# LSTM step: the cell state and its tanh in spent PSUM columns

### Which function is being tuned?

```python
xW = jnp.einsum('ntd,dk->ntk', x, Wx) + b
def step(carry, xw_t):
    prev_h, prev_c = carry
    a = xw_t + prev_h @ Wh
    i = sigmoid(a[:, :H]); f = sigmoid(a[:, H:2*H]); o = sigmoid(a[:, 2*H:3*H])
    g = jnp.tanh(a[:, 3*H:])
    next_c = f * prev_c + i * g
    next_h = o * jnp.tanh(next_c)
    return ((next_h, next_c), next_h)
```

### What does the change do?

The cell is formed twice: first in the first 16 of the step's 64 gate columns in PSUM, which the gates activation has read, then in SBUF for the next step. ScalarE reads the first and writes the tanh into the next 16 of those columns; both multiplications that form the state read it there. VectorE waits for the kept cell before the next step's products, and TensorE waits for `hidden` besides `h_hi` before its next products.

```diff
-        tanh_c = sb("tanh_c", [P, B], F32)
+        def spent(t):
+            slot = (t % BANK_STEPS) * GATES * B
+            return bank[(t // BANK_STEPS) % 2][:, slot:slot + GATES * B]
...
                 ac.wait_ge(cell, t + 1)
-                A.activation(tanh_c[:, :], gates_sb[:, nxt, GATES * B:], ACT.Tanh, scale=0.5).then_inc(tanh_done, 1)
+                A.activation(spent(t)[:, B:2 * B], spent(t)[:, 0:B], ACT.Tanh, scale=0.5).then_inc(tanh_done, 1)
...
                 pe.wait_ge(hidden_hi, t)
+                pe.wait_ge(hidden_f, t)
                 products_of(wh_hi, h_hi)
...
+                if t > 0:
+                    v.wait_ge(cell_kept, t)
                 v.wait_ge(gates_done, t + 1)
...
+                V.scalar_tensor_tensor(out=spent(t)[:, 0:B], in0=prod[:, B:2 * B], scalar=0.5, in1=prod[:, 0:B],
+                                       op0=ALU.mult, op1=ALU.add).then_inc(cell, 1)
                 V.scalar_tensor_tensor(out=G[:, nxt, 4 * B:5 * B], in0=prod[:, B:2 * B], scalar=0.5, in1=prod[:, 0:B],
-                                       op0=ALU.mult, op1=ALU.add).then_inc(cell, 1)
+                                       op0=ALU.mult, op1=ALU.add).then_inc(cell_kept, 1)
...
-                V.tensor_tensor(h_hi[:, now, :], o_scaled[:, :], tanh_c[:, :], ALU.mult).then_inc(hidden_hi, 1)
+                V.tensor_tensor(h_hi[:, now, :], o_scaled[:, :], spent(t)[:, B:2 * B], ALU.mult).then_inc(hidden_hi, 1)
                 hs = hidden[:, t * B:(t + 1) * B]
-                V.tensor_tensor(hs, o_scaled[:, :], tanh_c[:, :], ALU.mult).then_inc(hidden_f, 1)
+                V.tensor_tensor(hs, o_scaled[:, :], spent(t)[:, B:2 * B], ALU.mult).then_inc(hidden_f, 1)
```

More of the change, by code:

```diff
@@ L297, in adaln_attention_lstm_ffn @@
         cell = sem("cell")
+        cell_kept = sem("cell_kept")
         o_ready = sem("o_ready")
```

### Where does the old version spend its time?

The page is one execution under the profiler, slowest core; times in us unless marked ns, Lnnn a source line. Parts: engine busy times, 40 slices in busy tenths (PEclk is TensorE's granted clock), DMA queues, the critical chain, the costliest instruction groups (busy, mean ns, idle before and its releaser), DMA issues.

```text
span 347.2 us, 9251 instructions
## 1 busy us (share of the span) xinstructions
PE 282.5 (81%) x3510; PEld 176.0 (51%) x3510; DVE 230.8 (66%) x1077; ACT 179.4 (52%) x560; POOL 71.8 (21%) x95
## 2 busy tenths in 40 slices
PE   6949959898989889799979899987887877866243
PEld 2526725685757557667655666654444444321010
DVE  4885894658677776566577677655566565556866
ACT  7523964645464776555653664554225223239670
POOL 2732237800001009600010000001000000005624
PEclk9985996769596875555696765799899899987855
DMA  5500000000000000000000000000000000000003
GB/s 120 156 1 2 4 2 0 2 3 4 2 4 2 0 2 3 2 3 2 3 2 0 3 2 3 2 3 2 0 3 2 1 3 2 0 2 1 0 0 121
DMA packets 3772, 4.04 MB, mean 12 GB/s; under 512 B 1168, under 2 KB 2448, under 8 KB 3728
## 3 DMA queue, kind: packets, MB, share of 16 engines
q1 hardware_dynamic: 3360, 3.28, 3.3%
q10 hardware_dynamic: 368, 0.16, 0.2%
HBM read 2.40 MB, written 1.05 MB: 10 GB/s over the span
## 4 chain that ended last, share of the span: by engine, by line
PE 47%; DVE 26%; ACT 15%; issue 6%; POOL 4%; DMA 1%; ACTq 0%; DVEq 0%; POOLq 0%
PE bank L1343 13%; ACT tanh_c L963 5%; PE bank L1407 4%; DVE prod L1846 4%; ACT gates_sb L958 4%; POOL qk_r L529 4%; DVE h_hi L1854 4%; DVE gates_sb L1849 4%; PE bank L1245 4%; PE bank L1164 3%; PE bank L1252 3%; PE bank L1027 2%; PE bank L1187 2%; DVE neg_max L1632 2%; PE bank L1236 2%
## 5 line engine op out<-in xcount | busy, mean ns | idle before, releaser
L958 ACT ACTIVATE gates_sb<-bank 128x64 f32<-128x64 f32 x128 | 28.5, 223 | 73.7 <-PE bank L1343 71.6
L1343 PEld LDWEIGHTS bank<-h_hi,wh_hi 128*128 128x128 f16 x508 | 25.2, 103 | 73.8 <-DVE h_hi L1854 66.1
L1846 DVE SCALAR_TENSOR_TENSOR prod<-gates_sb 128x32 f32<-128x32 f32 x128 | 24.7, 193 | 46.7 <-ACT gates_sb L958 44.4
L1407 PE MATMUL bank<-ident_b,zero_w 128*128 128x512 bf16 x171 | 55.5, 423 | 0.0
L1343 PE MATMUL bank<-h_hi,wh_hi 128*128 128x16 f16 x508 | 34.4, 177 | 25.6 <-DVE h_hi L1854 24.7
L963 ACT ACTIVATE tanh_c<-gates_sb 128x16 f32<-128x16 f32 x128 | 27.6, 216 | 40.3 <-DVE gates_sb L1849 37.2
L1854 DVE TENSOR_TENSOR h_hi<-o_scaled,tanh_c 128x16 f16<-128x16 f32 x128 | 22.5, 176 | 25.3 <-ACT tanh_c L963 25.2
L1343 PE MATMUL bank<-h_lo,wh_hi 128*128 128x16 f16 x508 | 32.7, 174 | 0.1
L759 ACT ACTIVATE probs<-bank,gain_max 128x512 f32<-128x512 f32 (+1 forms) x44 | 29.4, 675 | 5.3 <-PE bank L1119 5.0
L1245 PE MATMUL bank<-x1T,wx_sb 128*128 128x128 f32 x128 | 31.7, 362 | 0.0
L1343 PE MATMUL bank<-h_hi,wh_lo 128*128 128x16 f16 x508 | 31.6, 172 | 0.0
(11 more groups left out here) (245 smaller groups left out, 524.8 us busy)
## 6 DMA issues: line engine op xcount, KB each, us to landing
xT_sb<-xT SPq DMA_DIRECT2D x4, 256.0 KB, 4.6
outT<-probs SPq DMA_DIRECT2D x4, 256.0 KB, 2.8
wh_sb<-Wh SPq DMA_DIRECT2D x1, 256.0 KB, 2.8
wx_sb<-Wx SPq DMA_DIRECT2D x1, 256.0 KB, 4.8
ffn_nat<-w_down SPq DMA_DIRECT2D x1, 176.0 KB, 3.0
ffn_nat<-w_gate SPq DMA_DIRECT2D x1, 128.0 KB, 3.4
ffn_nat<-w_up SPq DMA_DIRECT2D x1, 128.0 KB, 3.1
w_nat<-w_qkv ACTq DMA_DIRECT2D x1, 64.0 KB, 2.0
```

Source lines behind the costliest of these rows:

```text
L958: A.activation(gates_sb[:, now, 0:GATES * B], bank[(t // BANK_STEPS) % 2][:, slot:slot + GATES * B], ACT.Tanh, scale=scale).then_inc(gates ...
L1343: ins = E.matmul(bank[dst][:, col:col + B], w[:, g * P:(g + 1) * P], h[:, part, :], start=False, stop=True, skip_group_check=True)
L1407: E.matmul(bank[1 - ((t + 1) // BANK_STEPS) % 2][:, :], zero_w[:, :], ident_b[:, :].unsqueeze(1).broadcast_to([P, 4, P]), start=False, sto ...
L1846: V.scalar_tensor_tensor(out=prod[:, :], in0=G[:, now, 0:2 * B], scalar=1.0, in1=G[:, now, 3 * B:5 * B], op0=ALU.add, op1=ALU.mult).then_i ...
```

### How long did it take before?

| what | value |
|---|---|
| median of 3 runs | 346.61 us (346.26 to 347.09) |
| the profiled execution: its time / its span | 348.99 us / 347.2 us |
| mean granted TensorE clock in it | 0.775 |
| busy: PE, DVE, ACT | 81%, 66%, 52% of the span |
| chain that ended last, by engine | PE 47%, DVE 26%, ACT 15%, issue 6% |
| of it `tanh_c` L963 / `prod` L1846 / `h_hi` L1854 / `gates_sb` L1849 | 5% / 4% / 4% / 4% |
| ScalarE, gates (L958, 64 columns from PSUM) x128 | mean 223 ns |
| ScalarE, tanh of the cell (L963, 16 columns) x128 | mean 216 ns |
| VectorE, cell L1849 / `h_hi` L1854 / `hidden` L1856 x128 | mean 175 / 176 / 168 ns |
| first and last gates activation (L958) | 61.4 us, 308.4 us |
| granted clock, 110 to 150 us / 190 to 230 / 230 to 270 / 270 to 312 | 0.63 / 0.70 / 0.95 / 0.95 |

### What was predicted before the run?

In about 75 of 128 LSTM steps the loop itself was taken to bind, in the others TensorE; 0.04 us net in 75 steps gives 3.0 us, so 343.6 us, range 339.8 to 349.0.

### What happened to the run time?

The edit cost 4.2% of the run time.

The changed kernel takes 360.88 us (median of 10 executions, 357.33 to 364.37), the kernel before 346.53 us in the executions taken beside it (median of 10). The ratio is 1.0415, with a 95% interval of 1.0351 to 1.0479: slower by 14 us. Medians are of all executions; ratios leave out those over 1.5% above the fastest of their kernel.

A forecast was written before the change was run, and what follows sets the result against it.

The forecast's parts named there:

- the loop of products, gates, cell, tanh and state binds in about 75 steps: LSTM recurrence: h_hi's 4% of the span, 13.9 us at 176 ns each, is about 79 steps; 75 counted.
- The tanh was to gain 40 ns: Tanh in each binding step: 40 ns off for reading PSUM, perhaps 10 to 20 more for writing it.
- VectorE's read of PSUM: VectorE reading PSUM for h_hi: 16-column operation 174 ns from PSUM against 175 from SBUF, so no change.
- its write: VectorE writing the cell into PSUM: no row has such a write, taken at zero.
- The prediction's strongest case for a slower kernel: VectorE PSUM accesses 0.06 us dearer each on cell write and state reads: 352.6 us whole, about 349 partly hidden; slower 0.24.
- The wait for `hidden`: Products waiting for hidden: first group starts near 276.17 instead of 276.09, h_hi groups still clear before h_lo; at most 0.01 us.
- The gain was capped near 0.06 us: Second cell operation delays the scaled output gate about 0.1 us, still ending about with the tanh; gain capped near 0.06 us.
- 0.04 was forecast: Net gain in each binding step of the recurrence: 0.04 us, over 75 steps 3.0 us.

### Why was the prediction wrong?

It was wrong in direction: 343.6 us with a range of 339.8 to 349.0 was forecast, 360.88 us came.

The main cause is the order of two waits, and the prediction had no term for it. Turning the two new pairs of waits round, with every access and every dependency kept, took the changed kernel from 360.9 us to 345.0 us, and its undisturbed LSTM step from 1.88 to 1.75 us (the kernel before: 346.6 us and 1.76 us). Where two waits stand before one operation, the one written last is an instruction of its own ahead of it in this program. When it is also the last to be satisfied, the operation starts about 0.10 us after the release instead of 0.03 (VectorE), or 0.11 instead of 0.05 (TensorE's weight load). The change put the loop's own releases in that place twice a step: the gates behind the wait for the kept cell on VectorE, and `hidden` behind `h_hi` on TensorE. The sum of the single effects closes: a second wait for `hidden` alone took the step of the kernel before from 1.76 to 1.83 us, a long satisfied wait ahead of the gates' alone from 1.76 to 1.83 us too, and the change with its waits turned to 1.75; 0.07 and 0.07 more and 0.01 less give the 1.88 or 1.89 us of the changed kernel.

The Trainium skill, on its page Perfetto Trace Analysis, section Identifying Dependency Chains, tells that instructions that wait on multiple engines may have EventSemaphore instructions inserted ahead of them for the additional conditions. The trace agrees for the gates and the kept cell, which come from two engines. It shows one also for `h_hi` and `hidden`, which both come from VectorE: 127 on VectorE and 127 on TensorE, the 254 instructions more besides the second cell operation.

Step by step:

- That the loop of products, gates, cell, tanh and state binds in about 75 steps was right. 77 of the 127 periods of the kernel before are at most 1.80 us, and these grew by 11.8 us together in the profiled executions. A step longer by 0.12 us, 77 times, is 9.2 us of it.
- The tanh was to gain 40 ns by reading PSUM and perhaps 10 to 20 by writing it. It gained 48 (216 to 168). The Trainium skill, page ScalarE: Activation LUTs, section Step-by-step: what each stage is for, says that of the two destinations of a ScalarE operation PSUM has the lower latency. No run here parted read from write; the gain is 5 ns over the 43 that lay between a copy from SBUF (247) and another from PSUM (204), so a large gain by the write does not show.
- VectorE's read of PSUM was put at nothing, and its write, which no row showed, at nothing. Both hold nearly: 171 against 176 ns, and 183 against 175. The prediction's strongest case for a slower kernel, 0.06 us more on each of these accesses, did not happen; the kernel was slower by another way.
- The wait for `hidden` was to cost at most 0.01 us, with the load 0.05 us behind `hidden`'s end. Here the prediction failed, together with the next step. The load came 0.11 us behind it in the changed kernel, and the `h_lo` group was pushed back by 0.06 us. With this wait alone added to the kernel before it took 354.6 us against 346.6. The estimate used the gap of a single wait for a pair. With both new pairs turned round the load came after 0.05 us and the `h_lo` group 0.51 or 0.52 us behind `h_hi`'s start, as before the change, so the reasoning about `hidden` itself was sound.
- The wait for the kept cell was in the diff and in no term of the sum; that it is satisfied long before does not make it free. With only such a wait ahead of the gates' the kernel before took 356.4 us, and `prod` started 0.10 us behind the gates' end instead of 0.03. The two waits, put at 0.01 us and at nothing, were worth 0.13 us of a step (1.88 us against 1.75 with the waits turned); the tanh's gain of 0.04 that they were set against could not make up for that.
- The gain was capped near 0.06 us because the second cell operation delays the output gate. The gain was smaller for the same reason: `h_hi` waits for `o_scaled` in a wait written last, 0.10 us behind its end, so only 0.02 of the tanh's 0.048 us came through. With the two new pairs turned and nothing else moved the step was 0.01 us shorter than before the change, where 0.04 was forecast. With the second cell operation moved behind `o_scaled`, and the waits turned, the period was 1.71 us and the kernel took 341.0 us, ratio 0.986 (0.976 to 0.996) to the kernel before. So the placement in PSUM can give about what was forecast, 0.05 us a step against 0.04, but not in the order of waits and operations that the change had.

What stays open is the size beyond the 9.2 us. Steps bound by TensorE and those around clock changes grew as well: the 50 longer periods by 5.2 us. (These sums are from the profiled executions, which lie 15.8 us apart and not 14.3.) The mean granted clock was lower in the kernels with the longer steps: in the executions that the comparisons used it was 0.735 to 0.772 where the undisturbed step took 1.83 us or more (the changed kernel and the two with one wait added), and 0.774 to 0.801 where it took 1.76 us or less (the kernel before and the two with turned waits). Within each of the two groups it did not follow the step: 0.741 to 0.772 at 1.88 us, 0.740 to 0.744 at 1.83 us with the wait for `hidden`. In the profiled executions it was 0.74 after and 0.95 before between 230 and 270 us. That the longer step, with more idle time of TensorE in it, brings the lower clock would fit, but nothing was run that holds one and moves the other.

### What carries over to other kernels?

In a loop of short dependent operations, count the waits before each one, not only what they wait for: in this program a second wait that had long been satisfied still cost about 0.07 us a step where the binding wait was written behind it. Write the wait that ends last first, or fold the waits into one semaphore (which was not tried here). Before dropping a change of placement because it came out slower, look at the gaps between release and start, line by line: here the operations had become faster and the gaps longer.

### What did the runs show of the hardware?

- From a release to the operation's start took 0.03 us (VectorE and ScalarE) or 0.05 us (TensorE's weight load) when the operation itself carried the binding wait, and 0.10 us (VectorE, behind ScalarE or behind itself) or 0.11 to 0.12 us (TensorE's weight load) when that wait stood in an instruction of its own. These are medians of the last 22 steps.
- An EventSemaphore whose own wait was satisfied first cost nothing that shows where the operation carried the binding wait: with 127 of them more on each of VectorE and TensorE `prod` still started 0.03 us and the load 0.05 us after the release, as in the kernel before.
- A 16-column tanh took 168 ns from PSUM to PSUM and 216 ns from SBUF to SBUF.
- VectorE paid almost nothing for PSUM at 16 columns: 183 ns for a write against 175, 171 ns for a multiplication with one operand in PSUM against 176. The Trainium skill, page Perfetto Trace Analysis, section Optimizing Scalar/DVE Operations, gives VectorE about twice the access overhead on PSUM (125 ns against 60), and ScalarE a smaller one there (51 against 93). For ScalarE this case agrees, with 48 ns less; for VectorE it shows 8 ns more for the write and 5 ns less for the read, and the measurement decides.
